# The mixture-of-experts stage of an image block: order of the work on TensorE, buffers and loops

## The diff under test

TensorE does two pairs at a time: hidden(a), hidden(a+1), mix(a-2), mix(a-1), turn_z(a-2), turn_out(a-4), turn_out(a-3), turn_z(a-1); the first turn and the last four pairs go in an order of their own. gelu results and scaled W2 get four places instead of two. y and the output turned back lie in two banks each: pair i has both in bank 4 + i % 2, in different halves. ScalarE may start gelu after the first image of a pair. GpSimd loads the numbers of the experts of pair 0 ahead of its wait for the routing weights. The register loops of ScalarE, GpSimd and VectorE are unrolled, in orders that go two pairs at a time.

```diff
-        w2_s = sb("w2_s", [128, 2, 2, TOPK, C])
-        h_s = sb("h_s", [128, 2, 2, TOPK, TOK])
+        w2_s = sb("w2_s", [128, SLOTS, 2, TOPK, C])
+        h_s = sb("h_s", [128, SLOTS, 2, TOPK, TOK])
-        ps_y = bank(4)[:, 0:TOK]
-        ps_zc = bank(5)[:, 0:TOK]
+        ps_y = [bank(4 + r)[:, 0:TOK] for r in range(2)]
+        ps_zc = [bank(4 + r)[:, TOK:2 * TOK] for r in range(2)]
...
 # TensorE
-            def hidden(i, r, numbers):
+            def hidden(i, numbers):
...
-                mm.then_inc(s_h, 1)
+                    mm.then_inc(s_h, 1)          # after each image
...
-            def mix(i, r):
+            def mix(i):
                 pe.wait_ge(s_gelu, i + 1)
                 pe.wait_ge(s_w2s, i + 1)
-                if follows(i, 1):
-                    pe.wait_ge(s_z, i)
+                if i >= 2:
+                    pe.wait_ge(s_z, i - 1)
+                if i >= 4:
+                    pe.wait_ge(s_o, i - 3)
...
-            def turn_out(i, r):
+            def turn_out(i):
                 pe.wait_ge(s_zn, i + 1)
-                if follows(i, 1):
-                    pe.wait_ge(s_o, i)
+                if i >= 2:
+                    pe.wait_ge(s_o, i - 1)
+                if i + 2 < PAIRS:
+                    pe.wait_ge(s_z, i + 3)
...
-            for i in range(1, PAIRS + DEPTH):
-                r = i % 2
-                if 2 <= i < PAIRS:
-                    hidden(i, r, numbers)
-                run(mix, i - 1, 1 - r)
-                if i + 1 < PAIRS:
-                    numbers = expert_numbers(pe, i + 1)
-                run(turn_out, i - 4, r)
-                run(turn_z, i - 2, r)
+            numbers = expert_numbers(pe, 2), expert_numbers(pe, 3)
+            for a in range(2, PAIRS - 2, 2):
+                if a > 2:
+                    for n in range(2):
+                        hidden(a + n, numbers[n])
+                ahead = []
+                for n in range(2):
+                    if a == 2:
+                        hidden(a + n, numbers[n])
+                    mix(a - 2 + n)
+                    ahead.append(expert_numbers(pe, a + 2 + n))
+                numbers = ahead
+                turn_z(a - 2)
+                if a >= 4:
+                    turn_out(a - 4)
+                    turn_out(a - 3)
+                turn_z(a - 1)
+            for n in range(2):
+                i = PAIRS - 2 + n
+                hidden(i, numbers[n])
+                mix(i - 2)
+                turn_z(i - 2)
+                turn_out(i - 4)
+            for i in range(PAIRS - 2, PAIRS):
+                mix(i)
+                turn_z(i)
+                turn_out(i - 2)
+            for i in range(PAIRS - 2, PAIRS):
+                turn_out(i)
 # ScalarE
+            for i in range(2):
+                gelu(i)
+                split_high(2 * GROUPS - LATE + i)
+            for a in range(2, PAIRS - 2, 2):
+                gelu(a)
+                gelu(a + 1)
+                square_z(a - 2)
+                square_z(a - 1)
+            gelu(PAIRS - 2)
+            square_z(PAIRS - 4)
+            gelu(PAIRS - 1, (0,))
+            square_z(PAIRS - 3)
+            gelu(PAIRS - 1, (1,))
+            square_z(PAIRS - 2)
+            square_z(PAIRS - 1)
 # GpSimd
-            pool.wait_ge(s_rv, routed("w_sel"))
-            scale_w2(0, 0)
-            over_pairs(pool, turn)
+            pool.wait_ge(s_rv, routed("pack"))   # w_sel is waited for inside scale_w2(0)
+            for i in range(SLOTS):
+                scale_w2(i)
+            for i in range(0, PAIRS, 2):
+                inverse_root_z(i)
+                inverse_root_z(i + 1)
+                if i + SLOTS < PAIRS:
+                    scale_w2(i + SLOTS)
+                    scale_w2(i + SLOTS + 1)
 # VectorE
+            for a in range(2, PAIRS - 2, 2):
+                if a >= 4:
+                    normalise_z(a - 4)
+                    normalise_z(a - 3)
+                add_residual(a - 2)
+                if a == 2:
+                    for j in range(2 * GROUPS - LATE, 2 * GROUPS):
+                        split_low(j)
+                add_residual(a - 1)
+                if a >= 4:
+                    finish(a - 4)
+                    finish(a - 3)
+                variance_z(a - 2)
+                variance_z(a - 1)
+            a = PAIRS - 4
...
+            add_residual(a + 3)
+            normalise_z(a + 1)
+            variance_z(a + 3)
+            finish(a + 1)
+            for i in range(a + 2, PAIRS):
+                normalise_z(i)
+                finish(i)
```

More of the change, by code:

```diff
@@ L38 @@
 CAPACITY = float(-(-BATCH * TOK * 5 // (4 * E)))
-DEPTH = 4
+SLOTS = 4
 NS_STEPS = 3
@@ L257, in build @@
         s_w2s = sem("w2_scaled")
-        s_h = sem("h_done")
+        s_h = sem("h_of_image_done")
         s_gelu = sem("gelu_done")
@@ L294, in expert_numbers @@
         def expert_numbers(engine, i):
-            packed = engine.value_load(of_pair(e_pack, i), min_val=0, max_val=E ** (2 * TOPK) - 1)
+            packed = engine.value_load(e_pack[:, i:i + 1], min_val=0, max_val=E ** (2 * TOPK) - 1)
             numbers = [engine.snap(packed // E ** n % E, min_val=0, max_val=E - 1) for n in range(2 * TOPK)]
             return lambda b, k: numbers[b * TOPK + k]
[L300 to L324, removed]
         def per_c(ap):
@@ L513, in _ @@
                 step(*at)
-            def hidden(i, r, numbers):
-                if follows(i, 2):
+            def hidden(i, numbers):
+                if i >= 2:
                     pe.wait_ge(s_gelu, i - 1)
@@ L526, in hidden @@
                         for part in range(2):
-                            mm = nc.tensor.matmul(ps_h[r][:, at:at + TOK],
+                            mm = nc.tensor.matmul(ps_h[i % 2][:, at:at + TOK],
                                                   w1_split[:, bass.ds(e, 1), part, :].rearrange("c e f -> c (e f)"),
                                                   tl_split[:, i, b, :], start=(part == 0), stop=(part == 1))
-                mm.then_inc(s_h, 1)
+                    mm.then_inc(s_h, 1)
             pe.wait_ge(s_rv, routed("sums_apart"))
@@ L553, in _ @@
             pe.wait_ge(s_w1, 3)
-            hidden(0, 0, numbers)
+            hidden(0, numbers)
             pe.wait_ge(s_rv, routed("spread_weights"))
@@ L558, in _ @@
             numbers = expert_numbers(pe, 1)
-            hidden(1, 1, numbers)
+            hidden(1, numbers)
             pe.wait_ge(s_rv, routed("onehot_weights"))
@@ L565, in _ @@
             mm.then_inc(s_rp, 1)
-            def mix(i, r):
+            def mix(i):
                 pe.wait_ge(s_gelu, i + 1)
                 pe.wait_ge(s_w2s, i + 1)
-                if follows(i, 1):
-                    pe.wait_ge(s_z, i)
+                if i >= 2:
+                    pe.wait_ge(s_z, i - 1)
+                if i >= 4:
+                    pe.wait_ge(s_o, i - 3)
                 for k in range(TOPK):
                     for b in range(2):
-                        mm = nc.tensor.matmul(ps_y[b * C:(b + 1) * C, :], w2_s[:, r, b, k, :], h_s[:, r, b, k, :],
-                                              start=(k == 0), stop=(k == TOPK - 1))
+                        mm = nc.tensor.matmul(ps_y[i % 2][b * C:(b + 1) * C, :], w2_s[:, i % SLOTS, b, k, :],
+                                              h_s[:, i % SLOTS, b, k, :], start=(k == 0), stop=(k == TOPK - 1))
@@ L578, in mix, with turn_z @@
                 mm.then_inc(s_y, 1)
-            def turn_z(i, r):
+            def turn_z(i):
                 pe.wait_ge(s_z, i + 1)
-                if follows(i, 2):
+                if i >= 2:
                     pe.wait_ge(s_zn, i - 1)
                 for h in range(2):
-                    mm = nc.tensor.transpose(ps_zt[r][:, h * HALF:(h + 1) * HALF], z_s[:, r, h * HALF:(h + 1) * HALF],
-                                             const("ident"))
-                mm.then_inc(s_zt, 1)
@@ L590, in turn_out @@
-            def turn_out(i, r):
-                pe.wait_ge(s_zn, i + 1)
-                if follows(i, 1):
-                    pe.wait_ge(s_o, i)
-                for h in range(2):
-                    mm = nc.tensor.transpose(ps_zc[:, h * HALF:(h + 1) * HALF], zn_s[:, r, h, :], const("ident"))
+                    at = slice(h * HALF, (h + 1) * HALF)
+                    mm = nc.tensor.transpose(ps_zt[i % 2][:, at], z_s[:, i % 2, at], const("ident"))
+                mm.then_inc(s_zt, 1)
+            def turn_out(i):
+                pe.wait_ge(s_zn, i + 1)
+                if i >= 2:
+                    pe.wait_ge(s_o, i - 1)
+                if i + 2 < PAIRS:
+                    pe.wait_ge(s_z, i + 3)
+                for h in range(2):
+                    mm = nc.tensor.transpose(ps_zc[i % 2][:, h * HALF:(h + 1) * HALF], zn_s[:, i % 2, h, :],
+                                             const("ident"))
@@ L703, in _, with gelu @@
```

(84 more changed lines are left out.)

## What the kernel has to compute

```python
x = x + gate(layer_norm_c(x)) * layer_norm_c(x)      # first part
t = to_tokens(x)                                     # 256 tokens of 64 channels per image
u = layer_norm(t)
# router: two experts per image, with weights w_k
y = sum_k w_k * (gelu(u @ W1[e_k] + b1[e_k]) @ W2[e_k] + b2[e_k])    # 64 -> 128 -> 64
out = t + layer_norm(y + u)
```

## The kernel as it stood

| | |
|---|---|
| time, median of 3 runs | 129.72 us (128.18 to 131.22) |
| profiled execution: its own time | 128.99 us |
| profiled execution: span of the trace | 127.2 us |
| TensorE (PE) busy | 112.9 us, 89% |
| VectorE (DVE) busy | 86.4 us, 68% |
| ScalarE (ACT) busy | 80.2 us, 63% |
| GpSimd (POOL) busy | 69.2 us, 54% |
| chain that ended last | PE 54%, DVE 30%, ACT 5%, DMA 4%, issue 3% |

### Its profile

The page is one execution under the profiler, slowest core; times in us unless marked ns, Lnnn a source line. Parts: engine busy times, 40 slices in busy tenths (PEclk is TensorE's granted clock), DMA queues, the critical chain, the costliest instruction groups (busy, mean ns, idle before and its releaser), DMA issues.

```text
span 127.2 us, 3969 instructions
## 1 busy us (share of the span) xinstructions
PE 112.9 (89%) x1347; PEld 87.4 (69%) x1347; DVE 86.4 (68%) x224; ACT 80.2 (63%) x214; POOL 69.2 (54%) x112
## 2 busy tenths in 40 slices
PE   6999677998899989999869999899999999999631
PEld 6999446667799979989748886465666566666310
DVE  1059999999445697889999463165577557656861
ACT  4057204157666456579696786988988889888310
POOL 2059999033300069673594000668898788787360
PEclk9999999999999999999999999999999999999985
DMA  2999100000000000000202434214211211121122
GB/s 68 279 356 265 52 5 0 0 5 3 8 5 0 5 0 5 0 5 0 62 21 64 105 84 103 62 43 103 70 44 41 84 45 41 41 88 41 41 82 82
DMA packets 9840, 7.66 MB, mean 60 GB/s; under 512 B 992, under 2 KB 9568, under 8 KB 9824
## 3 DMA queue, kind: packets, MB, share of 16 engines
q1 hardware_dynamic: 9824, 7.44, 20.7%
HBM read 3.24 MB, written 2.10 MB: 42 GB/s over the span
## 4 chain that ended last, share of the span: by engine, by line
PE 54%; DVE 30%; ACT 5%; DMA 4%; issue 3%; SPq 1%; POOLq 1%; POOL 1%; ACTq 0%
PE ps L576 12%; PE ps L527 11%; PE ps L441 7%; DVE tm L814 6%; PE ps L487 5%; DVE var L809 4%; PE ps L596 4%; PE ps L368 4%; DMA xs<-in_x 4%; DVE cen L826 4%; DVE xs L923 3%; PE ps L450 3%; PE ps L586 3%; PE ps L385 2%; DVE tok_sum L820 2%
## 5 line engine op out<-in xcount | busy, mean ns | idle before, releaser
L712 ACT ACTIVATE h_s<-ps,b_sel,back_sel 128x256 f32<-128x256 f32 x64 | 30.9, 564 | 5.5 <-PE ps L527 5.5
L746 POOL TENSOR_TENSOR rstd<-var,minus_half 128x8 f32<-128x8 f32 x16 | 26.2, 1658 | 12.1 <-DVE var L809 12.1
L784 POOL TENSOR_TENSOR w_s<-w_all,w_sel 128x64 f32 (+1 forms) x64 | 17.9, 302 | 13.5 <-DVE onehot_w L1042 11.9
L793 POOL TENSOR_TENSOR zr_s<-zv_s,minus_half 128x4 f32<-128x4 f32 x16 | 16.1, 1007 | 7.8 <-DVE zv_s L1060 7.7
L368 PE MATMUL ps<-consts,xs 128*128 128x128 f32 x128 | 18.2, 296 | 0.5 <-DVE xs L923 0.5
L527 PE MATMUL ps<-tl_split,w_split 128*128 128x256 f16 x128 | 18.2, 275 | 0.2 <-issue 0.2
L576 PE MATMUL ps<-h_s,w_s 128*64 128x256 f32 x128 | 17.3, 391 | 1.0 <-POOL w_s L784 0.6
L1053 DVE SCALAR_TENSOR_TENSOR z_s<-ps,b_mix,tl_cm 128x256 f32<-128x256 f32 x16 | 7.7, 484 | 14.7 <-PE ps L576 13.5
L368 PEld LDWEIGHTS ps<-consts,xs 128*128 128x128 f32 x128 | 16.4, 206 | 1.6 <-DVE xs L923 0.8
L620 ACT ACTIVATE sq<-ps 128x512 f32<-128x512 f32 x16 | 9.6, 602 | 11.5 <-PE ps L368 11.5
L649 ACT COPY V<-ps 128x260 f32<-128x260 f32 (+1 forms) x28 | 10.3, 375 | 10.3 <-PE ps L441 9.6
(11 more groups left out here) (130 smaller groups left out, 175.6 us busy)
## 6 DMA issues: line engine op xcount, KB each, us to landing
xs<-in_x SPq DMA_DIRECT2D x8, 256.0 KB, 5.1
tl_split<-tl_half SPq DMA_DIRECT2D x32, 64.0 KB, 2.1
out_y<-xs SPq DMA_DIRECT2D x16, 128.0 KB, 1.7
w_all<-in_w SPq DMA_DIRECT2D x3, 256.0 KB, 6.5
smalls<-in_smalls SPq DMA_DIRECT2D x1, 178.0 KB, 5.8
consts<-in_consts SPq DMA_DIRECT2D x1, 105.5 KB, 4.5
consts<-in_consts SPq DMA_DIRECT2D x1, 64.0 KB, 1.9
```

The lines of the kernel that those rows point to most:

```text
L712: a = nc.scalar.activation(h_s[:, r, b, k, :], ps_h[r][:, at:at + TOK], ACT.Gelu, scale=of_pair(back_sel, 2 * i + b)[:, k:k + 1], bias=of_ ...
L746: nc.gpsimd.tensor_tensor(rstd[:, n, j, :], var[:, n, j, :], minus_half[:, 0:4 * HP], ALU.pow)\
L784: a = nc.gpsimd.tensor_tensor(w2_s[:, r, b, k, :], w2_all[:, bass.ds(e, 1), :].rearrange("f e c -> f (e c)"), of_pair(w_sel, 2 * i + b)[:, ...
L793: nc.gpsimd.tensor_tensor(zr_s[:, r, :], zv_s[:, r, :], minus_half[:, 0:4], ALU.pow).then_inc(s_zr, 1)
```

## A guess before measuring

TensorE was taken to set the pace at 2.54 us a pair, with ScalarE becoming joint bound at 2.32 us; 2.4 (steady) + 0.4 (start) + 0.4 (end) - 0.6 (shared bank) = 2.6 us off, giving 127.1 us, range 125.2 to 129.4 us.

## Timing with the edit

Slower: a run takes 8.1% more time than it did.

| | before | after |
|---|---|---|
| time, median of 4 runs each | 129.07 us | 139.31 us |
| ratio, 95% interval | | 1.0813 (1.0735 to 1.089) |
| profiled execution: its own time, span | 128.99 us, 127.2 us | 139.56 us, 137.7 us |

The account below looks back on a forecast made before the run.

Parts of the forecast that it names:

- about 0.2 us less, 2.34 us a pair: TensorE's steady turn in the expert part: two pairs at a time bring a pair from 2.54 us to 2.34 us.
- 0.2 us a pair for half the switches: TensorE's switches between kinds of work cost about 0.4 us of a pair; two pairs at a time halve them.
- ScalarE as the joint bound: ScalarE's gelu, 1.93 us, and square, 0.39 us, keep the pace from going below about 2.32 us a pair.
- The start: GpSimd loading expert numbers before the weights arrive takes at least 0.49 us off the chain; 0.4 us gain counted.
- The end: The last turn_z no longer queues behind a turn_out of 0.44 us, though it waits for a normalise: 0.4 us gain.
- 0.1 us a round for the shared bank: Second turn_out of a turn waits for add_residual of the pair just mixed: perhaps 0.1 us lost a round, 0.6 in all.
- The strongest way to the other side: Squares behind two gelus and roots on GpSimd lengthen VectorE's chain; TensorE stalls about 0.5 us in seven rounds: 131.0 us.

## Review

### Why the prediction was wrong

The forecast was 127.1 us and faster; it took 139.31 us. The main cause is register work of TensorE's own sequencer: the addresses of W1, which depend on the routing, and the loads of the expert numbers. With fixed experts on TensorE and nothing else altered, the changed kernel took 130.83 us, 8.5 us less. The same edit on the kernel before took 128.15 us against 128.82 us, 0.9 us less by the ratio of 0.9932 (0.9878 to 0.9986). The register work was there all along; the change laid it open. It isn't all: with register work gone from both kernels the change still costs 130.83 - 128.15 = 2.7 us, and in the profiles the last pairs alone lose more than that.

- **The step that failed: "about 0.2 us less, 2.34 us a pair".** It summed TensorE's pieces as if each kept its length in a new place, and register work had no term in it. The length of a hidden layer depended on the place: in the kernel before, the sequencer went ahead and computed addresses while the transposes ran, as the waits in front of it were passed early. In the new order the hidden layers stand right behind transposes that wait for a residual of the same round, and in one round of the trace the sequencer passed its wait for that residual at 106.4 us, as the residual ended. So the sequencer starts its register work 0.2 us ahead of the first matmul instead of 0.5 us, and there are 16 such matmuls in a row instead of 8. They take 2.77 us a round in place of 2.06 us for two hidden layers before, and a round takes 5.86 us where two turns took 5.08 us. The Trainium skill's page "Advanced Engine Details and Errata", section "Sequencer Loop", says that a sequencer pushes engine instructions into a queue but starts executing control instructions itself, in its microcode; the trace agrees, with register rows of 51 to 142 ns on the sequencer between the matmuls.
- **The term under it, 0.2 us a pair for half the switches, was about 0.1 us, and nothing of it was left.** It rested on two transposes that take 0.37 us and 0.22 us in the chain of waits; from start to start they take 0.27 us and 0.22 us. With fixed experts in both kernels, hidden layers and mixes of a round take 3.79 us where those of two turns take 3.96 us, and the transposes take 1.14 us where they take 0.98 us: 4.93 us against 4.94 us in all. Whether TensorE's own pieces or a loop of 4.9 us through GpSimd's roots and VectorE holds that round isn't shown: in the changed kernel with fixed experts the chain of waits runs through the loop; with its last pairs reordered as well, the rounds again take 4.93 us and the chain runs through TensorE.
- **ScalarE as the joint bound, forecast at 2.32 us a pair,** was not reached: the rounds took 2.93 us a pair, and 2.47 us with register work gone.
- **The start, forecast as 0.4 us gained, lost 2.1 us** up to hidden(4). GpSimd's earlier load of the numbers did not matter, since TensorE's own two loads now stood ahead of hidden(2): TensorE was idle for 1.83 us, and its granted clock fell from 1.00 to 0.50, the lower level of 1.2 GHz, where hidden(2) took 1.89 us (1.44 us for hidden(14), at a granted clock of 1.00). With fixed experts in both kernels hidden(4) started at 85.1 us after the change and at 86.7 us before it, so without register work the new start gains 1.6 us.
- **The end, forecast as 0.4 us gained, lost 4.2 us** from hidden(14) to the end (18.9 us against 14.7 us). Register work isn't the cause of this part: with fixed experts in both kernels the same stretch takes 18.4 us against 14.3 us. All of it lies between hidden(14) and the last mix, 10.1 us against 5.7 us. About 1.6 us is bookkeeping, as the new order has one more mix with its transposes to do there. Besides, TensorE waits after each mix for VectorE's residual before it can turn z, 1.3, 0.6 and 0.6 us. In the kernel before, turn_z follows its mix a turn later, and the only wait there is 0.4 us, for a gelu. The first of these residuals stands behind a normalise on VectorE; the other two start within 0.1 us of the end of their mix. Giving TensorE other work in the first of these waits changed the time by less than the runs can tell (139.13 us, 130.37 us with fixed experts); in the trace of the first, ScalarE takes the square of pair 12 ahead of the gelu of pair 15, and both came later. The cause of this part was not settled: the orders of ScalarE and VectorE at the end were not tried.
- **The 0.1 us a round for the shared bank** (a transpose that waits for the residual of the pair just mixed) is of the right kind and too small: the second turn_out of a round is held about 0.2 us by the residual, and the transposes of a round take 1.20 us in place of 0.98 us. The same wait stands in front of the register work on the sequencer, which the forecast did not count.
- **The strongest way to the other side was named wrongly.** It put a stall of 0.5 us in each of seven rounds on the loop through VectorE and GpSimd, and gave 131.0 us (127.1 us and seven such stalls are 130.6 us). That loop turns in 4.9 us, less than the 5.86 us of a round of the changed kernel. Had it set that round, taking register work from TensorE would not have shortened it.

The busy share doesn't show any of this. PE counts 86% busy in the changed kernel because a matmul that is waiting for its turn in a slow stream still overlaps the next one: each is shown as 272 to 281 ns long, whether they start every 0.11 us or every 0.17 us. The Trainium skill's page "Perfetto Trace Analysis", section "Identifying the Most-Contended Engine", calls matmul busy time a poor measure of how close a kernel is to its roofline, because matmuls are pipelined; the trace agrees, with 117.8 us busy after and 112.9 us before for the same 1347 matmuls.

Loads of numbers and computing of addresses were taken away together. That the steady rounds lose by the addresses and the start by the loads is read from the trace, not tested apart.

### What to carry to other kernels

Here each matmul with an address from a register cost TensorE's sequencer 51 to 142 ns of register work, hidden in one order and laid open in another. Before regrouping such instructions, read the sequencer's rows of that line, and see how far ahead of the engine they start and which waits stand in front of them. The length of a piece of a pipeline belongs to its place in the order: the same hidden layer took 1.03 us in one place and 1.39 us in the other. To tell a slow stream from a busy engine, compare the distance between starts, not the busy share.

### What the runs showed of the hardware that was not expected

In these traces matmuls of 256 columns in fp16 start 0.11 us apart when their addresses are constants (16 in 1.84 us) and 0.17 us apart when each has register work in front that was not done ahead (16 in 2.77 us). One load of expert numbers holds TensorE's sequencer for about 0.7 us (a TENSOR_LOAD of 0.30 to 0.35 us and register work of 0.15 us, with gaps). Putting a mix between two hidden layers did not hide the register work of the second, which still took 1.40 us, as such a load stood in front of it (140.12 us).

TensorE's clock fell at the start of the expert part when it had been idle for 1.83 us, and it fell as well when mix(0) filled that gap and only 0.29 us of idle time stood ahead of it (granted clock 0.52 from 81 to 83 us), while the kernel before kept 1.00 there. With fixed experts the kernel before had no matmul at all from 80 to 81 us, and kept 1.00 too. What decides between these was not settled.
